# Expert inputs of a fused cross-attention and gated-expert kernel: masked copies and transposes in place of products with diagonals, with a new order of calls

## The chip, the cores and the metric

The kernel runs on one Trainium2 chip, on all eight of its cores at once. Each core takes four of the 32 sequences, 256 tokens, and computes everything for them by itself; nothing is exchanged between cores. The time is the device time of the slowest core, in microseconds (us).

## The reference, cut to what matters

For each sequence of 64 tokens with D = 256 columns:

```
# layer 0: attention to a memory, a gate, a norm
mp    = memory @ W_mem.T                                # 64 x 256
attn  = softmax(x @ mp.T / 16)
ctx   = attn @ mp
gate  = sigmoid(concat(x, ctx) @ W_gate.T + b)
x     = rms(x + gate * ctx) * norm_w                    # "fused" is x + gate * ctx
# layer 1: vm says for each token which of two experts (v, l) is its own
h     = rms(x) * ln_in
qkv   = where(vm, h @ v_qkv, h @ l_qkv)                 # 256 x 768 each
q, k  = rotary(q), rotary(k)
a     = causal attention, 16 heads of 16
x2    = x + where(vm, a @ v_dense, a @ l_dense)
cross = attention of (rms(x2) * ln_cross) @ cq_w on the memory, 16 heads of 8
x3    = x2 + cross @ cdense_w
m     = rms(x3) * ln_mlp
out   = x3 + where(vm, mlp_v(m), mlp_l(m))              # silu(m Wg) * (m Wu) @ Wd, inner 688
```

The choice between experts is made on the input of a product: row i of the input is multiplied by pick[e][i], which is 1 for the token's own expert and 0 for the other, and the two products are summed. The scale of the norm (one number for each token) is applied behind the products, its weight (one number for each column) ahead of them.

## The kernel before

**Tiles and engines.** A core's 256 tokens are two tiles of 128 (t = 0, 1), and nearly every step is one call for each tile. The large products take their operands as two parts, a rounded one (`_hi`) and the rest (`_lo`), and add three products: hi by hi, lo by hi, hi by lo. TensorE multiplies; ScalarE and VectorE move results out of PSUM, split them and do the elementwise work; GpSimd makes the low parts of most weights and the inverse square roots (`root`, `root_both`); SyncE's queue issues all loads.

**What sets the order.** Each engine has a list of calls written out by hand (TensorE's from `first_warm` to `down`, ScalarE's from `bias_high`/`wmt_out` to `split_h`, and so on) and runs it in that order; semaphores make a call wait for what it needs. There is no loop over tiles: a call that stands late in a list can't start before those ahead of it. `warm_start`, `warm_gate`, `warm_probs` and `warm_norm` are products of zeros (tile `idle`, 128x256) whose result nobody reads.

**Weights.** Fifteen chunks (0 to 3 qkv, 4 dense, 5 to 10 gate and up, 11 to 13 down, 14 the rest of down) go through `stage`, a ring of five slots. Chunk n takes slot n mod 5 and is loaded once the chunk before it in the slot has been split (`w_lo_r`). `split_chunk` (ScalarE) or `split_hi` (VectorE) rounds a chunk, `split_lo` (GpSimd; VectorE for chunks 0 to 3) makes its low part.

**The steps that the change touches.**
- Start: `x_tok` (transposes of x back to tokens), `wmt`, `q0_product`, `scores0`, the softmax `softmax0_and_picks` on VectorE (L618 to L638), which also makes `pick`; `gm_product` and `gate_x` for the gate; `positions` (L647 to L655, needs `gxf`), which makes a table index for the rotary angles.
- `context_gate(t)` ends the gate's product of tile t; `gate(t)` is its tanh (L379, ScalarE); `fuse(t)` makes the fused row `f` on VectorE (L662, L595).
- `diagonals(t)`: ScalarE copies the identity scaled by `pick` into `diag`, 128x128 for each expert. `fused_t(t)` multiplies the two column halves of `f` by both diagonals at once, 128x256 results, which gives the masked and transposed input of both experts in bank H(t).
- `split_ft` makes `t_hi` (ScalarE) and `t_lo` (VectorE) out of that bank, with the weight column as the scale.
- MLP: `add_cross(t)` makes x3; `x3_weigh(t)` multiplies it by the norm weight (L749, VectorE, the weight broadcast to all rows in `w_late`); `mi_high` (ScalarE) and `mi_low` (VectorE, L592) split it; `mlp_input_t(t)` multiplies both parts by the diagonals (bank G(t) and H(t)); `mi_high_out` (ScalarE) and `mi_low_out` (VectorE, L761) bring them to `t_hi` and `t_lo`, which `gate_up` reads: eight products of `t_hi`, then four of `t_lo`, for each third of the inner columns.
- `w_late` holds the cross attention's weights. `cross_q_weights` on GpSimd scales a part of it and so waits for its landing, with everything behind it in GpSimd's list.

Of the kernel before, what the change touches and what calls it, by code (L numbers as in the profile page):

```python
# [17 lines left out]
P = 128  # L18
# [25 lines left out]
AT_TRIG = AT_LN + 3 * KD  # L44
# [5 lines left out]
def build_program(nc, a, out):  # L50
    with ExitStack() as ctx:
# [14 lines left out]
        w_late = sb("w_late", [P, 2 * C + KD * C + 2 * D])  # L66
# [31 lines left out]
        mi_hi, mi_lo = sb("mi_hi", [P, NT, D], F32R), sb("mi_lo", [P, NT, D], F32R)  # L98
# [5 lines left out]
        diag = sb("diag", [P, NT, E, P], F32R)  # L104
# [4 lines left out]
        ln = fixed[:, AT_LN:AT_LN + 3 * KD].rearrange("p (n k) -> p n k", n=3)  # L109
# [27 lines left out]
        w_cdense, ln_mlp = w_late[:, at_cdense:at_cdense + D], w_late[:, at_cdense + D:]  # L137
# [75 lines left out]
        def down_chunk(n):  # L213
# [12 lines left out]
        mask_set, is1, pick_v, picks, half_r, diag_r = (  # L226
            sem(n) for n in "mask_set is1 pick_v picks half_r diag_r".split())
# [20 lines left out]
        mi_r, mi_hi_r, mi_lo_r, mit_hi_mm, mit_lo_mm, mit_hi_r, mit_lo_r = (  # L248
            sem(n) for n in "mi_r mi_hi_r mi_lo_r mit_hi_mm mit_lo_mm mit_hi_r mit_lo_r".split())
# [9 lines left out]
        def _(sp):  # L259
# [8 lines left out]
            sp.dma_start(w_gate_m, a["w_gate_m"]).then_inc(gate_m_in, 16)  # L268
            sp.dma_start(b_row[:, :], a["b_gate"]).then_inc(b_in, 16)
            sp.dma_start(gxf[:, :], a["gxf"]).then_inc(gxf_in, 16)  # L270
            load_chunk(0)
            load_chunk(1)
            load_chunk(2)
            load_chunk(3)
            sp.dma_start(norm0[:, :], a["norm0"]).then_inc(norm0_in, 16)
            load_chunk(5)
            load_chunk(4)
            load_chunk(7)
            sp.dma_start(w_late[:, :], a["w_late"]).then_inc(late_in, 16)
            load_chunk(6)  # L280
            load_chunk(10)
            load_chunk(8)
            load_chunk(9)
            load_chunk(14)
            load_chunk(12)
            load_chunk(13)
            load_chunk(11)
            for t in range(NT):
                sp.wait_ge(y_r, t + 1)
                sp.dma_start(out[t], y[:, t, :]).then_inc(stored, 16)  # L290
# [3 lines left out]
        def _(act):  # L294
# [184 lines left out]
            act.preload_act_table(ACT.Exp)  # L479
            wmt_out()  # L480
            q0_out()
            mask_tables()
            c_tok_out(0)
            bias_high()
            exp0()
            gm_out()
            c_tok_out(1)
# [3 lines left out]
            diagonals(0)  # L491
            diagonals(1)
            gate(0)
            gate(1)
            split_chunk(1)
            split_chunk(2)
            split_ft(0)
            split_ft(1)
            squares_f(0)
            trig_out()  # L500
            squares_g(0)
            squares_f(1)
            trig_scale(0)
            squares_g(1)
            values_out(0)
            residual(0)
            fill_vblk(0)
            trig_scale(1)
            split_chunk(5)
            q_out(0)  # L510
            split_chunk(4)
            values_out(1)
            fill_vblk(1)
            q_out(1)
            split_chunk(7)
            probs(0, 0, 0)
            probs(0, 0, 1)
            probs_t_out(0, 0, 0)
            probs(1, 0, 0)
            probs_t_out(0, 0, 1)  # L520
            probs(1, 0, 1)
# [976 lines left out]
```

## Time and profile before

| what | us |
|---|---|
| median of 3 runs | 85.02 (84.97 to 85.06) |
| the profiled execution | 85.09 |
| span of its slowest core, core 7 | 83.3 |
| spans of all cores | 81.8 to 83.3 |
| TensorE busy | 76.2 (92%) |
| ScalarE, VectorE, GpSimd busy | 48.4, 43.7, 31.2 |

The span is what the trace shows, from the first to the last instruction of one core; the difference of 1.8 us to the execution's time lies around it. A "busy" matmul is not always one at its full rate: ends of matmuls are modelled and overlap, so the step from one start to the next says more than the duration. In lines of the timeline a matmul of plain fp32 operands stands as two records. Each line of the chain of waits is one piece of the work that ended last, followed back from the end.

### The profile page before, as it was taken

How to read it: one execution, taken by the hardware profiler on the slowest of the kernel's cores; microseconds unless marked ns; L12 is line 12 of the kernel's file. 1: busy time of each engine (PE TensorE's matmuls, PEld its weight loads, DVE VectorE, ACT ScalarE, POOL GpSimd, SP SyncE). 2: the span in 40 equal slices, each digit the busy share in tenths (PEclk: the TensorE clock that was granted, in tenths of full speed). 3: DMA queues.
4: the chain of work that ended last, by engine and by line, in shares of the span. 5: the costliest groups of instructions: out<-in, count | busy, mean ns of one | idle time of the engine just before them, and what ended most of it. 6: DMA issues, size and time to landing. Idle time of an engine off the chain costs nothing.

```text
span 83.3 us, 1634 instructions; the slowest of 8 cores (81.8 to 83.3 us)
## 1 busy us (share of the span) xinstructions
PE 76.2 (92%) x615; PEld 62.0 (74%) x615; DVE 43.7 (52%) x118; ACT 48.4 (58%) x117; POOL 31.2 (37%) x36
## 2 busy tenths in 40 slices
PE   4979999999999979999969999888999999999960
PEld 4968864787979658788827687647898878887950
DVE  2000695999898944346772625492493046603720
ACT  6005949796389999988997588444566306103000
POOL 4600000004422999607309901993609920000000
PEclk9999999999999999999999999999999999999999
DMA  0888981490893039700280000006400000000011
GB/s 3 267 185 253 279 320 44 122 366 16 230 401 140 0 74 347 181 4 0 67 309 10 0 0 0 8 0 222 155 0 0 0 0 0 8 0 0 12 51 63
DMA packets 3321, 8.61 MB, mean 103 GB/s; under 512 B 369, under 2 KB 882, under 8 KB 3314
## 3 DMA queue, kind: packets, MB, share of 16 engines
q1 hardware_dynamic: 3314, 8.52, 32.1%
q8 instruction: 5, 0.08, 0.4%
q14 instruction: 2, 0.02, 0.1%
HBM read 8.25 MB, written 0.26 MB: 102 GB/s over the span
## 4 chain that ended last, share of the span: by engine, by line
PE 71%; ACT 11%; DVE 6%; DMA 5%; issue 3%; DVEq 0%
PE ps L939 61%; PE ps L1175 6%; DMA xw<-in_xw 5%; ACT vblk L296 3%; ACT ckblk L296 2%; DVE f L749 2%; PE ps L1270 1%; PE ps L1029 1%; DVE res L595 1%; ACT dense_hi L296 1%; ACT v_tok L296 1%; ACT q_t L296 1%; DVE top L707 1%; ACT sm L428 1%; DVE t_lo L761 1%
## 5 line engine op out<-in xcount | busy, mean ns | idle before, releaser
L859 POOL TENSOR_TENSOR gu_lo<-stage,gu_hi 128x1024 fp32r<-128x1024 f32 (+1 forms) x6 | 12.8, 2138 | 6.4 <-ACT gu_hi L296 6.4
L863 POOL TENSOR_TENSOR rms<-mean_sq,minus_half 128x1 f32<-128x1 f32 x6 | 3.6, 596 | 17.7 <-ACT sm L311 10.8
L939 PE MATMUL ps<-gu_hi,t_hi 128*128 128x512 f32 (+1 forms) x24 | 9.2, 383 | 0.0
L939 PE MATMUL ps<-gu_lo,t_hi 128*128 128x512 f32 (+1 forms) x24 | 8.9, 371 | 0.0
L939 PE MATMUL ps<-idle 128*128 128x256 f32 x31 | 7.0, 362 | 1.2 <-DVE idle L598 1.2
L859 POOL TENSOR_TENSOR down_lo<-stage,down_hi 128x1024 fp32r<-128x1024 f32 (+1 forms) x3 | 6.1, 2034 | 4.0 <-ACT down_hi L296 4.0
L707 DVE TENSOR_REDUCE top<-ps 128x8 fp32r<-128x512 f32 x8 | 5.2, 686 | 3.6 <-PE ps L939 3.6
L471 ACT ACTIVATE h<-ps,norm_half 128x256 f32<-128x256 f32 (+1 forms) x6 | 2.7, 452 | 7.4 <-PE ps L939 7.4
L939 PEld LDWEIGHTS ps<-idle 128*128 128x128 f32 x31 | 5.7, 251 | 1.4 <-DVE idle L598 1.2
L939 PE MATMUL ps<-gu_hi,t_lo 128*128 128x512 f32 (+1 forms) x24 | 6.1, 377 | 0.6 <-DVE t_lo L761 0.6
L592 DVE TENSOR_TENSOR h_lo<-ps,h_hi 128x256 fp32r<-128x256 f32 x6 | 2.4, 424 | 7.8 <-ACT h_hi L296 7.7
L939 PE MATMUL ps<-down_hi,h_hi 128*128 128x256 f32 (+1 forms) x18 | 5.8, 324 | 0.0
L939 PE MATMUL ps<-down_hi,h_lo 128*128 128x256 f32 (+1 forms) x18 | 5.7, 319 | 0.0
L296 ACT ACTIVATE gu_hi<-stage 128x1024 fp32r<-128x1024 f32 (+1 forms) x6 | 5.6, 960 | 0.0
L939 PE MATMUL ps<-qkv_hi,t_hi 128*128 128x512 f32 (+1 forms) x16 | 5.5, 347 | 0.0
L939 PEld LDWEIGHTS ps<-gu_hi,t_lo 128*128 128x128 f32 x24 | 4.3, 188 | 1.7 <-DVE t_lo L761 1.0
L939 PE MATMUL ps<-qkv_lo,t_hi 128*128 128x512 f32 (+1 forms) x16 | 5.4, 338 | 0.0
L1175 PE MATMUL ps<-ident,sm 128*128 128x128 f32 x32 | 5.1, 283 | 0.1
L296 ACT ACTIVATE sm<-ps 128x512 f32<-128x512 f32 x8 | 4.7, 598 | 0.9 <-PE ps L1175 0.8
L939 PEld LDWEIGHTS ps<-gu_hi,t_hi 128*128 128x128 f32 x24 | 4.5, 188 | 0.9 <-ACT t_hi L296 0.3
L939 PEld LDWEIGHTS ps<-gu_lo,t_hi 128*128 128x128 f32 x24 | 4.5, 188 | 0.6
L939 PE MATMUL ps<-down_lo,h_hi 128*128 128x256 f32 (+1 forms) x15 | 4.8, 318 | 0.0
(183 smaller groups left out, 186.1 us busy)
## 6 DMA issues: line engine op xcount, KB each, us to landing
stage<-in_w_gu SPq DMA_DIRECT2D x4, 512.0 KB, 5.2
stage<-in_w_qkv SPq DMA_DIRECT2D x4, 384.0 KB, 8.3
stage<-in_w_down SPq DMA_DIRECT2D x2, 512.0 KB, 4.2
stage<-in_w_gu SPq DMA_DIRECT2D x2, 352.0 KB, 3.6
stage<-in_w_dense SPq DMA_DIRECT2D x1, 512.0 KB, 5.4
w_late<-in_w_late SPq DMA_DIRECT2D x1, 512.0 KB, 6.7
xw<-in_xw SPq DMA_DIRECT2D x1, 384.0 KB, 4.2
gxf<-in_gxf SPq DMA_DIRECT2D x1, 313.0 KB, 5.6
```

The costliest lines, as they stand in the source:

```text
L296: return act.activation(out_, in_, ACT.Copy, scale=scale)
L428: act.activation(sm[:, t, c, :].rearrange("p (j n) -> p j n", j=2), half_banks(t, c), ACT.Exp, scale=float(HD) ** -0.5 if k == 0 else rms[ ...
L471: act.activation(h_part(t, j), ps[:, part_bank(t, j), 0:PARTS[j]], ACT.Tanh, scale=norm_half[:, t:t + 1]).then_inc(th_r, 1)
L592: return dve.tensor_tensor(out_, full, f32(hi_part), ALU.subtract)
L595: return dve.scalar_tensor_tensor(out=out_, in0=in0, scalar=factor, in1=in1, op0=ALU.mult, op1=ALU.add)
L707: dve.tensor_reduce(top[:, t, c, :].rearrange("p (j g) -> p j g", j=2), half_banks(t, c).rearrange("p j (g s) -> p j g s", s=S), AX_X, ALU ...
L749: dve.tensor_tensor(f[:, t, 0:D], res[:, t, 0:D], ln_mlp, ALU.mult).then_inc(mi_r, 1)
L761: dve.tensor_copy(t_lo[:, :, :, tile(t)], ps[:, H(t), :].rearrange("p (k e n) -> p k e n", k=KD, e=E)).then_inc(mit_lo_r, 1)
L859: pool.tensor_tensor(lo, stage[0:rows, n % RING, 0:cols], f32(hi), ALU.subtract).then_inc(w_lo_r[n % RING], 1)
L863: pool.tensor_tensor(rms[:, n, t:t + 1], mean_sq[:, n, t:t + 1], minus_half[:, :], ALU.pow).then_inc(rms_r[n], 1)
L939: return pe.matmul(o, lhs, rhs, start=start, stop=stop, skip_group_check=True)
L1175: last = pe.transpose(ps[:, SC(t, c), i * P:(i + 1) * P], sm[:, t, c, i * P:(i + 1) * P], ident[:, :])
```

## The change

It does four things.

1. The diagonals are gone. `fused_v(t)` (ScalarE) and `fused_l(t)` (VectorE) write `f` times `pick` of their expert into a new tile `masked`, and `fused_t(t)` transposes its four 128x128 blocks into bank H(t), expert l first. `by_expert_t` is the helper.
2. For the MLP `mlp_masked(t)` (ScalarE) writes both masked copies of x3, `mlp_input_t(t)` transposes the four blocks into bank G(t), and the norm weight is applied where the result is read: `mlp_high` (ScalarE) and `mlp_low` (VectorE) work on it with the weight column as their scale, in one step for each half of the columns. `x3_weigh`, `mi_high`, `mi_low` and their outputs are gone. The weight moves from `w_late` (512 KB to 384 KB) to `gxf` (two columns more).
3. `gate_up` waits for each half of `t_hi` by itself.
4. The lists of calls of all five engines, the queue of loads included, are written in another order. There are 33 idle products instead of 31: 16 instead of 14 ahead of the first transposes, and 17 behind them as before, in other places.

```diff
-            def diagonals(t):
-                act.wait_ge(picks, 1)
-                for e in range(E):
-                    last = copy(diag[:, t, e, :], ident[:, :], pick[:, e, t:t + 1])
-                last.then_inc(diag_r, 1)
+            def fused_v(t):
+                act.wait_ge(fused, t + 1)
+                act.wait_ge(picks, 1)
+                copy(masked[:, t, 0, :], f[:, t, 0:D], pick[:, 0, t:t + 1]).then_inc(f_v_r, 1)
...
-            def mi_high(t):
-                act.wait_ge(mi_r, t + 1)
-                copy(mi_hi[:, t, :], f[:, t, 0:D]).then_inc(mi_hi_r, 1)
-            def mi_high_out(t):
-                act.wait_ge(mit_hi_mm, t + 1)
-                copy(t_hi[:, :, :, tile(t)], ps[:, G(t), :].rearrange("p (k e n) -> p k e n", k=KD, e=E)
-                     ).then_inc(mit_hi_r, 1)
+            def mlp_masked(t):
+                act.wait_ge(x3_r, t + 1)
+                for e in range(E):
+                    copy(masked[:, t, e, :], res[:, t, 0:D], pick[:, e, t:t + 1]).then_inc(mi_r, 1)
+            def mlp_high(t):
+                act.wait_ge(mit_mm, t + 1)
+                for k in range(KD):
+                    copy(t_hi[:, k, :, tile(t)], ps[:, G(t), k * E * P:(k + 1) * E * P].rearrange("p (e n) -> p e n", e=E),
+                         ln[:, 3, k:k + 1]).then_inc(mit_hi_r, 1)
...
+            def by_expert_t(t, e, bank):
+                for k in range(KD):
+                    at = (k * E + e) * P
+                    last = pe.transpose(ps[:, bank, at:at + P], masked[:, t, e, k * P:(k + 1) * P], ident[:, :])
+                return last
             def fused_t(t):
-                pe.wait_ge(fused, t + 1)
-                pe.wait_ge(diag_r, t + 1)
-                for k in range(KD):
-                    last = mm(ps[:, H(t), k * E * P:(k + 1) * E * P], f[:, t, k * P:(k + 1) * P], f32(diag[:, t]))
-                last.then_inc(ft_mm, 1)
+                pe.wait_ge(am_r, t + 1)
+                pe.wait_ge(f_l_r, t + 1)
+                by_expert_t(t, 1, H(t))
+                pe.wait_ge(f_v_r, t + 1)
+                by_expert_t(t, 0, H(t)).then_inc(ft_mm, 1)
```

The start of VectorE's list:

```diff
-            softmax0_and_picks()
             bias_low()
             positions()
+            softmax0_and_picks()
             split_hi(0)
             split_lo(0)
+            split_hi(3)
+            split_lo(3)
             fuse(0)
+            fused_l(0)
```

A part of GpSimd's list, where `root(0, 0)` stood ahead of `root_both(0)` before:

```diff
+            root_both(0)
+            split_lo(4)
+            root_both(1)
+            cross_q_weights()
+            split_lo(7)
             root(0, 0)
```

**TensorE, from the transpose of layer 0's probabilities to the first qkv product.** `xw` holds x, `w_l` the gate's weights for the context, `am` the context, `c_tok` the memory. Before:

```order
L1055 MATMUL ps<-ident,p 128x128
L939 MATMUL ps<-gxf,xw 128x256
L939 MATMUL ps<-p,c_tok 128x64 x4
L939 MATMUL ps<-b_hi,ones_row 128x256
L939 MATMUL ps<-b_lo,ones_row 128x256
L939 MATMUL ps<-b_hi,ones_row 128x256
L939 MATMUL ps<-b_lo,ones_row 128x256
L939 MATMUL ps<-w_l,am 128x512 x2
L939 MATMUL ps<-gxf,onehot 128x32
L939 MATMUL ps<-idle 128x256 x5
L939 MATMUL ps<-diag,f 128x256 x4
L939 MATMUL ps<-qkv_hi,t_hi 128x512
```

After, from the first `context_gate` on (row 27 of TensorE's list):

```order
L935 MATMUL ps<-w_l,am 128x512
L935 MATMUL ps<-gxf,xw 128x256
L935 MATMUL ps<-idle 128x256
L935 MATMUL ps<-gxf,xw 128x256
L935 MATMUL ps<-b_hi,ones_row 128x256
L935 MATMUL ps<-b_lo,ones_row 128x256
L935 MATMUL ps<-idle 128x256
L935 MATMUL ps<-gxf,onehot 128x32
L935 MATMUL ps<-idle 128x256
L1077 MATMUL ps<-ident,masked 128x128 x4
L935 MATMUL ps<-w_l,am 128x512
L935 MATMUL ps<-qkv_hi,t_hi 128x512
```

Tile 1's gate products, which stood ahead of tile 0's context gate, now stand behind it; tile 0's input is transposed ahead of tile 1's context gate, and tile 1's (not shown) behind twelve of tile 0's qkv products.

**TensorE at the start of the MLP**, from the last cross attention products (`cvblk`) to the first low products of `gate_up(0, 0)`. Before:

```order
L939 MATMUL ps<-cvblk,sm 64x18 x16
L939 MATMUL ps<-idle 128x256 x2
L1231 MATMUL ps<-ident,cctx_n 128x128
L939 MATMUL ps<-diag,mi_hi 128x256 x2
L939 MATMUL ps<-diag,mi_lo 128x256 x2
L939 MATMUL ps<-w_late,cctx_t 128x256
L939 MATMUL ps<-gu_hi,t_hi 128x512
```

After:

```order
L935 MATMUL ps<-cvblk,sm 64x18 x16
L935 MATMUL ps<-idle 128x256
L1077 MATMUL ps<-ident,masked 128x128 x4
L1232 MATMUL ps<-ident,cctx_n 128x128
L935 MATMUL ps<-gu_hi,t_hi 128x512
L935 MATMUL ps<-gu_lo,t_hi 128x512
```

`cross_dense(1)` (`w_late,cctx_t`) has moved from ahead of `gate_up(0, 0)` to behind all twelve of its products, and `mlp_input_t(1)` from behind `gate_up(0, 0)` to behind `gate_up(0, 1)`.

**SyncE's queue of loads**, from the one behind the qkv chunks on, with what a load waits for. Before:

```order
L275 DMA norm<-in_norm 128x256
L264 DMA stage<-in_w_gu 128x1024 [waits w_lo_r0]
L264 DMA stage<-in_w_dense 128x1024
L264 DMA stage<-in_w_gu 128x1024 [waits w_lo_r2]
L279 DMA w_late<-in_w_late 128x1024
L264 DMA stage<-in_w_gu 128x1024 [waits w_lo_r1]
```

After:

```order
L274 DMA norm<-in_norm 128x256
L263 DMA stage<-in_w_dense 128x1024
L263 DMA stage<-in_w_gu 128x1024 [waits w_lo_r0]
L263 DMA stage<-in_w_gu 128x1024 [waits w_lo_r3]
L263 DMA stage<-in_w_gu 128x1024 [waits w_lo_r2]
L263 DMA stage<-in_w_gu 128x704 [waits w_lo_r4]
L280 DMA w_late<-in_w_late 128x768
L263 DMA stage<-in_w_gu 128x1024 [waits w_lo_r1]
```

The load of `w_late` now stands behind that of chunk 9, which waits until the low part of the dense weights (slot 4) is made. Ahead of these rows `gxf` and `w_gate_m` have changed places: `gxf` is issued one place earlier.

## Rows read from the trace of the kernel before

**Rows 1.** The page: busy time of the engines, and TensorE's granted clock in 40 slices.

```profile
PE 76.2 (92%) x615; PEld 62.0 (74%) x615; DVE 43.7 (52%) x118; ACT 48.4 (58%) x117; POOL 31.2 (37%) x36
...
PEclk9999999999999999999999999999999999999999
```

**Rows 2.** The chain of waits in order of time: start us, us, what.

```profile
0.73 4.25 DMA xw<-in_xw
...
32.26 0.44 PE ps L1175 x4
...
34.68 0.59 PE ps L1175 x4
...
54.35 1.44 DVE f L749
55.80 0.61 DVE t_lo L761
...
56.45 9.22 PE ps L939 x44
```

**Rows 3.** Timeline of TensorE, start: start us, us, engine, line, operation, [idle before].

```profile
5.02 1.11 PE L1029 MATMUL ps<-ident,xw 128*128 128x128 f32 x4 [0.49 <-DMA xw<-in_xw]
...
8.22 0.45 PE L939 MATMUL ps<-c_t,q 128*64 128x64 f32 x8
...
11.06 0.30 PE L1055 MATMUL ps<-ident,p 128*128 128x128 f32 x1
...
12.99 1.98 PE L939 MATMUL ps<-w_l,am 128*128 128x512 f32 x4
...
15.93 1.89 PE L939 MATMUL ps<-diag,f 128*128 128x256 f32 x8
17.52 0.53 PE L939 MATMUL ps<-qkv_hi,t_hi 128*128 128x512 f32 x1
```

**Rows 4.** Timeline of VectorE, start.

```profile
8.72 0.29 DVE L618 TENSOR_REDUCE top<-ps 128x2 f32<-128x128 f32 x1 [7.45 <-PE ps L939]
...
11.02 0.17 DVE L647 CAST pos_f<-gxf 64x64 f32<-64x64 int32 x1
...
11.93 0.28 DVE L655 TENSOR_SCALAR onehot<-pos_f,gxf 64x128 f32<-64x128 f32 x1
...
15.02 0.42 DVE L595 SCALAR_TENSOR_TENSOR f<-f,ps 128x256 f32<-128x256 f32 x1
```

**Rows 5.** Timeline of ScalarE: the first gate, a chunk's rounding, the MLP input's rounding.

```profile
14.15 0.38 ACT L379 ACTIVATE f<-ps 128x256 f32<-128x256 f32 x1
...
26.63 1.04 ACT L296 ACTIVATE dense_hi<-stage 128x1024 fp32r<-128x1024 f32 x1
...
51.63 0.42 ACT L296 ACTIVATE mi_hi<-f 128x256 fp32r<-128x256 f32 x1
```

**Rows 6.** Loads: queue, count, KB each, median us from issue to landing.

```profile
w_late<-in_w_late SPq DMA_DIRECT2D x1, 512.0 KB, 6.7
...
gxf<-in_gxf SPq DMA_DIRECT2D x1, 313.0 KB, 5.6
w_l<-in_w_gate_m SPq DMA_DIRECT2D x1, 256.0 KB, 4.2
```

**Rows 7.** Timeline of SyncE: the issue of gxf.

```profile
2.56 0.34 SPq L270 DMA_DIRECT2D gxf<-in_gxf  x1
```

**Rows 8.** Timeline of TensorE, later: first dense product, a cross attention step, an MLP product.

```profile
36.79 0.47 PE L939 MATMUL ps<-dense_hi,ctx_hi 128*128 128x512 f32 x1
...
48.31 0.49 PE L939 MATMUL ps<-top,minus_r 128*128 128x256 f32 x2
...
57.96 0.39 PE L939 MATMUL ps<-gu_hi,t_hi 128*128 128x512 f32 x1
```

**Rows 9.** Timeline of GpSimd: the low part of the dense weights.

```profile
30.11 2.35 POOL L859 TENSOR_TENSOR dense_lo<-stage,dense_hi 128x1024 fp32r<-128x1024 f32 x1
```

**Rows 10.** The page's groups of instructions: the idle products.

```profile
L939 PE MATMUL ps<-idle 128*128 128x256 f32 x31 | 7.0, 362 | 1.2 <-DVE idle L598 1.2
```

More of the change, by code:

```diff
@@ L43 @@
 AT_LN = 8
-AT_TRIG = AT_LN + 3 * KD
+AT_TRIG = AT_LN + 4 * KD
 AT_POS = AT_TRIG + 2 * HD
@@ L533, in _ @@
             cq_out(0)
-            split_chunk(8)
-            squares_x2(1)
-            x2_t_out(1)
-            probs(0, 1, 0)
-            cq_out(1)
-            probs(0, 1, 1)
-            probs_t_out(0, 1, 0)
-            probs_t_out(0, 1, 1)
+            squares_x2(0)
+            ctx_t_out(1)
+            split_chunk(9)
+            residual(1)
+            probs(0, 1, 0)
+            probs(0, 1, 1)
+            x2_t_out(1)
+            probs_t_out(0, 1, 0)
+            cq_out(1)
+            probs_t_out(0, 1, 1)
+            squares_x2(1)
             probs(1, 1, 0)
@@ L666, in fuse, with fused_l @@
                 weighted_sum(x, x, 0.5, ps[:, XT, t * D:(t + 1) * D]).then_inc(fused, 1)
+            def fused_l(t):
+                dve.wait_ge(fused, t + 1)
+                dve.wait_ge(picks, 1)
+                dve.tensor_scalar(masked[:, t, 1, :], f[:, t, 0:D], pick[:, 1, t:t + 1], None, ALU.mult).then_inc(f_l_r, 1)
             def weigh(t):
@@ L1308, in _ @@
             warm_start()
+            warm_start()
+            warm_start()
+            wmt()
             x_tok(0)
-            x_tok(1)
-            wmt()
             q0_product()
             warm_start()
+            ctx_tok()
             warm_start()
             warm_start()
+            scores0()
+            gate_x(0, 0)
+            gate_x(0, 1)
+            gm_product()
+            x_tok(1)
+            probs0_t()
             warm_start()
             warm_start()
-            ctx_tok()
@@ L1347, in _ @@
+            scores(0)
+            warm_gate()
             qkv_low(1)
-            queries_t(0)
-            mask(0)
+            less_top(0, 0, 0)
+            less_top(0, 0, 1)
             qkv_values(1)
-            scores(0)
+            probs_t(0, 0, 0)
+            probs_t(0, 0, 1)
             keys_t(1)
             queries_t(1)
+            values(0, 0, 0)
+            values(0, 0, 1)
             mask(1)
-            less_top(0, 0, 0)
             scores(1)
-            less_top(0, 0, 1)
@@ L1358, in _ @@
-            probs_t(0, 0, 0)
+            context_t(0)
+            ctx_kv()
             less_top(1, 0, 0)
-            probs_t(0, 0, 1)
             less_top(1, 0, 1)
-            values(0, 0, 0)
+            dense(0)
             probs_t(1, 0, 0)
-            values(0, 0, 1)
             probs_t(1, 0, 1)
+            cross_input_t(0)
             values(1, 0, 0)
-            context_t(0)
             values(1, 0, 1)
-            dense(0)
             warm_probs(1, 0)
+            cross_q(0)
@@ L1371, in _ @@
             warm_probs(1, 0)
             context_t(1)
-            ctx_kv()
-            cross_input_t(0)
+            cross_scores(0)
             dense(1)
-            cross_q(0)
-            cross_scores(0)
+            less_top(0, 1, 0)
+            less_top(0, 1, 1)
             cross_input_t(1)
-            less_top(0, 1, 0)
+            probs_t(0, 1, 0)
+            probs_t(0, 1, 1)
             cross_q(1)
-            less_top(0, 1, 1)
-            probs_t(0, 1, 0)
+            values(0, 1, 0)
```

260 lines of the change are left out of this document (115 added, 145 removed).

## The prediction

> **What bounds the kernel now.** I read the page first: TensorE is busy 92% of the span at full granted clock in every slice, the others for 37 to 58% [rows 1]. So only two things can change the time: less work on TensorE, or less time in which it stands or turns over zeros. The chain of waits, read next, shows where it stands. It begins with the load of xw, which nothing shortens, is mostly TensorE, and has one long detour late: VectorE multiplies x3 by the norm weight in a step that takes 1.44 us, then brings t_lo out in 0.61 us, and only then TensorE goes on, at 56.45 [rows 2]. TensorE's timeline gives the marks against which I lay the new order: `scores0` at 8.22, the probabilities' transpose at 11.06, the context gates at 12.99, the products with diagonals at 15.93, the first qkv product at 17.52 [rows 3], the first dense product at 36.79, the last `less_top` at 48.31, `gate_up(0, 1)` at 57.96 [rows 8]. Behind that last mark it runs without a gap to the end, and the change leaves that stretch's products as they are; so the question is how much earlier it comes.
>
> **Work taken away.** The products with diagonals take from 15.93 to 17.52, 1.6 us for both tiles [rows 3]. Four transposes of 128x128 take 0.44 us where a plain product follows, 0.59 us where small products of the attention follow [rows 2]. So each tile costs 0.44 instead of 0.8: 0.7 us less in all. In the MLP eight transposes stand where eight fp32r products stood; I count nothing for the exchange itself.
>
> **Part one, the start.** I lay the calls down in their new order, each with the step that it has in the timeline of before.
> - `x_tok(1)` leaves the stretch ahead of `q0_product`. All of `x_tok` took 1.11 us [rows 3]; half of it is 0.5. With two idle products fewer ahead of it `scores0` can start at about 7.5 instead of 8.22.
> - Against that `positions` now runs ahead of the softmax on VectorE. It takes from 11.02 to 12.21, 1.2 us [rows 4], and needs gxf. That was issued at 2.56 [rows 7] and took 5.6 us [rows 6], so 8.2. Now it is issued one place earlier, about 0.45 us, at 2.1, with 256 KB fewer ahead of it. Its flight lies between that of the load whose place it takes (4.2) and its own (5.6) [rows 6]: it lands between 6.3 and 7.7. I take 7.0, since loads of one queue have landed one behind the other. `positions` then ends at 8.2, when `scores0` has just brought the scores. With 7.7 it ends at 8.9, a little behind the 8.72 of before [rows 4]; both ends stay for the range (0.7 us).
> - Three gate products stood ahead of the probabilities' transpose; now two do, and `x_tok(1)`. The transpose comes at 10.2 instead of 11.06, and tile 0's context gate at 11.9 instead of 12.99 [rows 3].
> - `gate(0)` comes at 13.05 instead of 14.15 [rows 5]. `fuse(0)` ended at 15.44 (15.02 plus 0.42) [rows 4]; now at 14.3. VectorE has done chunks 0 and 3 by then.
> - Added: between `fuse(0)` and the transposes lie the masked copies, one on each engine side by side. The trace has no such copy; the nearest rows are the rounding of the same 128x256 tile on ScalarE, 0.42 [rows 5], and a VectorE step of that shape, 0.42 [rows 4]. Below nothing it can't be. I take 0.4. What was queued behind the waiting ScalarE (`split_chunk(2)`, then `split_ft(0)`) moves with it. TensorE has gate products of tile 1 and the table's product to do till 14.6, so little of the 0.4 is seen.
> - `fused_t(0)` at 14.7, then the second context gate (half of 1.98 [rows 3]) covers `split_ft(0)`; the first qkv product comes at 16.05 instead of 17.52. Tile 1's transposes are still owed (0.44), one idle product (0.12) is not. **Lead: 1.47 - 0.44 + 0.12 = 1.15 us.**
>
> **Part two, the self attention.** In the old order both tiles reach softmax together, and TensorE waits on ScalarE and VectorE in turn. In the new one tile 0 is a stage ahead: its scores, keys and softmax lie beside tile 1's qkv products. ScalarE is then busy without a pause from 23 to 37, and sets the pace: each rounding of a chunk is 1.04 us [rows 5] and stands in front of what follows it. Laid down call by call, tile 1's last `values` end at 36.8, just where the old order began `dense(0)` at 36.79 [rows 8], but `dense(0)` (1.45), `ctx_kv` (0.9) and tile 0's `cross_input_t` (0.2) are done by then. **Lead 2.5 us**, 1.35 more. Waits that I find there: 0.35 for `add_dense(0)`, 0.35 for the second fused row.
>
> **Part three, cross attention and MLP input.** The second `less_top` of tile 1 comes at 45.2 instead of 48.31 [rows 8], a lead of 3.1. Then the MLP input: before, x3 went through a multiply on VectorE, a rounding, a difference, two pairs of products and two copies. Now it goes through two masked copies (0.65), four transposes (0.44) and two half copies; the high part is there at 49.6, and the low part (two VectorE steps of 0.42 [rows 4]) at 50.7, well ahead of the eight products of t_hi. The wait for t_lo behind the 1.44 us multiply [rows 2] has nothing in its place; next latest is the masked copy itself. `cross_dense(1)` behind twelve products costs tile 1 nothing, as two whole thirds cover its chain. `gate_up(0, 1)` comes at 52.9 instead of 57.96; owed is `mlp_input_t(1)`, 0.44. **Lead 5.05 - 0.44 = 4.6 us.**
>
> **What I take back.** I laid transposes at 0.44 everywhere. Where small products follow they take 0.59 [rows 2], and this happens at five places in the new order: 5 x 0.15 = 0.75. **Sum: 4.6 - 0.75 = 3.85 us.** Against the profiled execution, 85.09, that is 81.2; the median is 0.07 below the execution, so 81.2 stands for both. Of the 3.85 us 0.7 are work; the rest are waits, which a hand-laid order tends to see too few of. So the range reaches further up than down.
>
> **The loads** move too. The dense chunk is issued at once and lands before ScalarE wants it. `w_late` now waits for the low part of the dense weights. GpSimd makes that in 2.35 us [rows 9], from 18.8 on by my laying; so w_late is issued at 21.5 and lands, with its old 6.7 us [rows 6], at 28.2. GpSimd stands in `cross_q_weights` till then, and behind it three low parts, `root(0, 0)` (31.1, wanted at 33.0) and `root(2, 0)` (wanted at 40.4). There are 1.9 us to spare; nothing is counted. The down chunks' low parts are done at 65.2, 1.7 ahead of `down(0)`.
>
> **The rivals.**
> - *The start gives nothing and the queues bind.* gxf lands at 7.7 or later, the softmax starts no earlier than before, and each engine change in parts two and three has a wait of some tenths that I don't see. For it: cores differ in when their loads land. Against it: TensorE's own list allowed the early mark. Then part one gives 0.4 and the rest half: 0.4 + (3.45 - 0.75) / 2 = 1.75, so 83.3.
> - *w_late late.* If its flight is 10 us rather than 6.7, the 1.9 us to spare are gone and 1.4 us fall on `residual(0)` and the cross attention's roots: 82.6. Flights of loads behind others are long in this trace; but less is in flight here than at the start.
> - *The lead is lost in the tail.* The down weights are not ready and `down(0)` waits: the lead is given back, 85. Against it: 1.7 us to spare.
>
> The Trainium skill, "TensorE: Matmul & The Clock Gate", part on PE-mode transposes, says that transposes don't count as busy for the clock as other products do, which speaks against an edit that puts 16 of them where products with diagonals stood. The trace of before has its attention stages full of transposes at full clock [rows 1], so it doesn't bear the rule out so far. By the rule the time would be the last rival's, without it the forecast's.
>
> **Chances.** Forecast, 80.2 to 82.3: 0.56. Queues bind, 82.3 to 84.4: 0.20. w_late: 0.10. Lead lost in the tail, within 0.2% (about what a measurement here can tell from no change): 0.04. Clock, slower: 0.10. Faster 0.86, same 0.04, slower 0.10. The range 80.0 to 84.4 leaves out the last two and a little at the bottom.
>
> **What would show it.** First `scores0` near 7.5 and first qkv product near 16.05; if it stands at 17, gxf or the masked copies are to blame, told apart by whether `positions` or `fuse(0)` is late. `dense(0)` before tile 1's `values`, both done at 36.8 to 37.5. No wait for t_lo. `gate_up(0, 1)` at 53 to 54. GpSimd's wait for w_late ending by 30. Wrong would make it: a granted clock under full, or a wait of over a microsecond on TensorE behind ScalarE between 23 and 45.

## The result, and the profile after

The changed kernel takes 85.59 us (median of 85.55 and 85.62, the first of them the profiled execution) against 85.04 before: ratio 1.0065, 95% interval 1.004 to 1.0089. It is slower by 0.65%; the forecast was 81.2 us. Two more of its runs, at 87.2 and 87.5, in which one core had a mean granted clock of 0.98, are left out, as are the slow runs of every version below.

The page of the changed kernel, busy time and granted clock:

```profile
span 83.8 us, 1646 instructions; the slowest of 8 cores (80.8 to 83.8 us)
...
PE 75.1 (90%) x617; PEld 60.9 (73%) x617; DVE 45.4 (54%) x118; ACT 48.5 (58%) x119; POOL 30.3 (36%) x36
...
PEclk9999999999999999999999999999999999999998
```

Beside [rows 1]: TensorE has 1.1 us less work, and the span is not shorter, so it waits more. The clock is full but for the last slice. The waits of TensorE, by what ended them (us in total, times, longest):

```profile
PE ps L935 <- ACT t_hi L295: 1.6, 2, 1.3
PE ps L935 <- DMA gxf<-in_gxf: 1.3, 1, 1.3
PE ps L935 <- DVE idle L598: 1.2, 1, 1.2
PE ps L1220 <- DVE res L595: 1.0, 2, 0.7
PE ps L1051 <- DVE p L638: 0.6, 1, 0.6
```

The wait for t_lo of [rows 2] is gone, as meant. In its place stand two waits of 1.3 us in the first 24 us. TensorE's timeline of the start, as in [rows 3]:

```profile
6.68 0.45 PE L935 MATMUL ps<-c_t,q 128*64 128x64 f32 x8
8.39 1.13 PE L935 MATMUL ps<-gxf,xw 128*128 128x256 f32 x4 [1.26 <-DMA gxf<-in_gxf]
...
11.46 0.33 PE L1051 MATMUL ps<-ident,p 128*128 128x128 f32 x1 [0.61 <-DVE p L638]
...
13.30 1.10 PE L935 MATMUL ps<-w_l,am 128*128 128x512 f32 x2
...
16.61 0.60 PE L1077 MATMUL ps<-ident,masked 128*128 128x128 f32 x4
...
17.77 0.53 PE L935 MATMUL ps<-qkv_hi,t_hi 128*128 128x512 f32 x1
...
24.02 0.50 PE L935 MATMUL ps<-qkv_hi,t_hi 128*128 128x512 f32 x1 [1.30 <-ACT t_hi L295]
```

`scores0` does come early (6.68 against 8.22), and the lead is gone at the next row: gxf lands at about 8.35. VectorE beside it, as in [rows 4]:

```profile
8.37 0.19 DVE L647 CAST pos_f<-gxf 64x64 f32<-64x64 int32 x1 [3.24 <-DMA gxf<-in_gxf]
...
9.61 0.28 DVE L618 TENSOR_REDUCE top<-ps 128x2 f32<-128x128 f32 x1
...
15.76 0.35 DVE L671 TENSOR_SCALAR masked<-f,pick 128x256 f32<-128x256 f32 x1
...
20.43 2.63 DVE L676 TENSOR_TENSOR res<-f,norm 128x256 f32<-128x256 f32 x1
```

`positions` waits for gxf, and the softmax behind it starts at 9.61, 0.9 later than before. The last row is the second wait's cause. The same multiply took 0.42 us for tile 0; for tile 1 it takes 2.63. ScalarE's squares, and `split_ft(1)` behind them, wait for it:

```profile
23.10 0.42 ACT L310 ACTIVATE sm<-res 128x256 f32<-128x256 f32 x1 [2.17 <-DVE res L676]
...
23.51 0.82 ACT L295 ACTIVATE t_hi<-ps,qkv_scale 128x256 fp32r<-128x256 f32 x2
```

GpSimd, beside the long multiply, on the same core:

```profile
20.40 2.38 POOL L855 TENSOR_TENSOR dense_lo<-stage,dense_hi 128x1024 fp32r<-128x1024 f32 x1
```

GpSimd's record starts 30 ns before VectorE's, and VectorE's step ends 0.28 us after GpSimd's. On core 4 of the same execution the two start as close together and it goes the other way (two rows of VectorE, the second of which reads PSUM; then GpSimd's):

```profile
19.28 0.42 DVE L676 TENSOR_TENSOR res<-f,norm 128x256 f32<-128x256 f32 x1
19.85 0.42 DVE L692 TENSOR_TENSOR sm<-ps,trig_s 128x256 f32<-128x256 f32 x1
```

```profile
19.26 2.71 POOL L855 TENSOR_TENSOR dense_lo<-stage,dense_hi 128x1024 fp32r<-128x1024 f32 x1
```

There the multiply keeps its 0.42 and GpSimd's step takes 0.33 longer; VectorE's next step runs beside it unhindered. The eight cores fall in two groups by this: on cores 0, 1, 5, 7 the multiply took about 2.65 us and the spans are 82.7 to 83.8; on 2, 3, 4, 6 it took 0.42, GpSimd 2.69 to 2.71, and the spans are 80.8 to 82.2. From the first qkv product to the last product of TensorE all four cores of the first group took 63.0 us and all four of the second 61.1 to 61.2: the long multiply (below: the block) costs 1.9 us. Core 4's first qkv product stands at 16.64, and tile 1's first row of 512 columns 4.82 behind it, where core 7 took 6.25:

```profile
21.46 0.40 PE L935 MATMUL ps<-qkv_hi,t_hi 128*128 128x512 f32 x1
```

The 1.44 us multiply of [rows 2] looks like the same thing: it ends at 55.79, 0.27 behind GpSimd's low part of gate weights, on the same core of the kernel before:

```profile
53.13 2.39 POOL L859 TENSOR_TENSOR gu_lo<-stage,gu_hi 128x1024 fp32r<-128x1024 f32 x1
```

The Trainium skill ("SBUF — State Buffer", Who interferes with whom) says that a VectorE instruction with two SBUF inputs contends with a GpSimd one that reads SBUF, and that the order of issue decides which of the two is blocked; the two groups of cores agree, though GpSimd's record starts 10 to 30 ns ahead in both, so the records don't show what decided between them.

The later marks as in [rows 8]: first dense product 36.61 (36.79 before), last `less_top` 49.83 (48.31), `gate_up(0, 1)`:

```profile
53.39 0.70 PE L1077 MATMUL ps<-ident,masked 128*128 128x128 f32 x4
...
54.65 0.50 PE L935 MATMUL ps<-gu_hi,t_hi 128*128 128x512 f32 x1 [0.34 <-ACT t_hi L295]
...
57.79 0.58 PE L935 MATMUL ps<-gu_hi,t_hi 128*128 128x512 f32 x1
```

So `gate_up(0, 1)` is 0.17 earlier than before, and tile 1's transposes (0.44) are still owed; TensorE's last product starts at 80.74, against 80.29 before.

### The profile page after: what moved, and what is told of

It is laid out like the page before. It is cut to its first block, busy times and chain, and to the rows that moved or that the text cites. A ratio compares the mean times of both kernels' runs of the same rounds, so it can differ in the third digit from the quotient of the medians.

```text
span 83.8 us, 1646 instructions; the slowest of 8 cores (80.8 to 83.8 us)
## 1 busy us (share of the span) xinstructions
PE 75.1 (90%) x617; PEld 60.9 (73%) x617; DVE 45.4 (54%) x118; ACT 48.5 (58%) x119; POOL 30.3 (36%) x36
## 4 chain that ended last, share of the span: by engine, by line
PE 62%; DVE 18%; DMA 7%; issue 4%; ACT 4%; SPq 1%; DVEq 0%; ACTq 0%
PE ps L935 53%; DMA gxf<-in_gxf 7%; DVE res L676 3%; PE ps L1176 3%; DVE res L595 2%; DVE qkv_lo L582 2%; DVE top L712 2%; PE ps L1266 1%; ACT masked L295 1%; PE ps L1220 1%; DVE cvblk L733 1%; DVE f L662 1%; ACT t_hi L295 1%; PE ps L1202 1%; PE ps L1130 1%
## 5 line engine op out<-in xcount | busy, mean ns | idle before, releaser
L935 PE MATMUL ps<-idle 128*128 128x256 f32 x33 | 8.8, 383 | 1.2 <-DVE idle L598 1.2
L935 PEld LDWEIGHTS ps<-idle 128*128 128x128 f32 x33 | 6.4, 258 | 1.6 <-DVE idle L598 1.2
L295 ACT ACTIVATE h_hi<-ps 128x256 fp32r<-128x256 f32 x6 | 2.2, 384 | 7.4 <-PE ps L935 3.7
L874 POOL TENSOR_SCALAR both<-mean_sq 128x1 f32<-128x1 f32 x2 | 0.5, 264 | 12.7 <-ACT sm L310 12.7
L935 PEld LDWEIGHTS ps<-qkv_hi,t_hi 128*128 128x128 f32 x16 | 3.0, 188 | 2.3 <-ACT t_hi L295 2.0
```

The costliest lines, as they stand in the source:

```text
L295: return act.activation(out_, in_, ACT.Copy, scale=scale)
L935: return pe.matmul(o, lhs, rhs, start=start, stop=stop, skip_group_check=True)
```

## The experiments

Times of a group share their runs of the kernel before: 85.24 for the first four, 85.00 for the next four, 85.14 for the last four. Versions of one group are compared by their times, versions of different groups by their ratios to the kernel before.

**The start moved back.** The theory then: what the reorder of the start costs is gxf and `positions` ahead of the softmax.

```diff
+ sp.dma_start(w_gate_m ...)      (ahead of b_row and gxf)
- bias_low() positions() softmax0_and_picks()
+ softmax0_and_picks() bias_low() positions()
- scores0() gate_x(0, 0) gate_x(0, 1) gm_product()
+ scores0() gm_product() gate_x(0, 0) gate_x(0, 1)
```

> The changed kernel with its start put back to the old order in three places: w_gate_m is loaded ahead of gxf, VectorE makes the softmax ahead of the positions, and TensorE runs gm_product ahead of tile 0's two gate_x. Theory (two causes, the late gxf being one): TensorE no longer stands 1.26 us for gxf, the probabilities' transpose comes near 10 instead of 11.46 us, the time is 84.2 (1.4 us below the changed kernel's 85.6). Rival (what stands behind sets the pace, the start is hidden by it): 85.4 to 85.7.

Measured 87.42 us (87.22 to 87.62), ratio 1.0247 (1.0196 to 1.0297): both expectations missed. The order of the steps on VectorE had shifted against GpSimd's, and now the masked copy of tile 1 met `dense_lo`, on all cores (rows of VectorE):

```profile
20.25 2.45 DVE L671 TENSOR_SCALAR masked<-f,pick 128x256 f32<-128x256 f32 x1
```

and of TensorE, which waits for it, and whose granted clock then falls:

```profile
22.85 0.63 PE L1077 MATMUL ps<-ident,masked 128*128 128x128 f32 x4 [2.17 <-DVE masked L671]
...
23.66 0.28 PE L935 MATMUL ps<-qkv_hi,t_hi 128*128 128x256 f32 x1
...
24.67 0.41 PE L935 MATMUL ps<-qkv_hi,t_hi 128*128 128x256 f32 x1
```

Products of 256 columns followed each other by 0.12 us until 23.9 and by 0.21 after it. Over windows (start:end, length, busy time of PE, PEld, DVE, ACT, POOL with instructions, PEclk, DMA share, GB/s) the granted clock is

```profile
20.00:23.00 3.00, 0.83 (x5) 0.38 (x5) 2.90 (x6) 0.73 (x3) 2.55 (x2) 1.00 0.45 161
23.00:27.50 4.50, 4.50 (x23) 4.00 (x23) 2.35 (x9) 2.36 (x8) 0.82 (x2) 0.62 0.68 193
```

0.83 us busy in three, then 1.2 GHz for most of the 4.5 us. Six of the eight cores fell so (0.62 to 0.77 in this window), two with the same wait did not. A one-input step is blocked like the two-input multiply, so it is not the kind of step alone that matters, but what it meets.

**The low split on GpSimd, one place later.**

```diff
- root_both(0) split_lo(4) root_both(1)
+ root_both(0) root_both(1) split_lo(4)
```

> The changed kernel with GpSimd's low part of the dense weights put behind root_both(1), so that it no longer runs beside VectorE's multiply by the norm (weigh(1)). Theory: that multiply took 2.63 us instead of 0.42 because both engines read two SBUF operands at once; apart, it takes 0.42 on every core, TensorE's wait of 1.3 us ahead of the first qkv product of tile 1 goes, the time is 84.2. Rival (the multiply waits for something else, a load or its input): it stays above 1 us, and the time at 85.6. Second rival: the later dense weights delay w_late and dense(0), 85.0.

84.99 us (84.64 to 85.88), ratio 0.9969 (0.9921 to 1.0017). The multiply is back at 0.42 on all cores:

```profile
20.85 0.42 DVE L676 TENSOR_TENSOR res<-f,norm 128x256 f32<-128x256 f32 x1
```

and tile 1's first qkv product doesn't wait. By the ratios that is 0.8 us below the changed kernel (0.6 by the times), where the block is worth 1.9. The rest is lost again: the dense chunk's stage is freed later, w_late is issued at 26.78 instead of 23.17, and gate chunk 6 comes behind it. ScalarE waits 1.70 us for that chunk at 34.34 on the slowest core. On the four cores with such a wait of 1.7 us it is 62.2 us from first qkv product to last product, on the three where it is at most 0.6 it is 61.1. So the forecast of 84.2 missed, and the second rival, 85.0 through a late w_late, came.

**Both.** The start's three calls back and the split later.

> Both edits of the two runs before. Theory (two separate causes, and the rest of the forecast's laying holds): their gains add, 82.8 or below. Rival (ScalarE's list sets the pace from 26 us on, so that an earlier start of tile 1 only waits longer there): 84 or more.

84.70 us, ratio 0.9931 (0.99 to 0.9961), 0.3 below the version before it: the theory (82.8) missed, and the rival, 84 or more, came. ScalarE waits 1.0 to 1.9 us for chunk 6 on six of the eight cores.

**The new arithmetic in the old order.** The kernel before, every call in its place, with masked copies and transposes for the expert inputs and the new MLP input.

```diff
- diagonals(0) diagonals(1) gate(0) gate(1) split_chunk(1) split_chunk(2)
+ gate(0) gate(1) fused_v(0) split_chunk(1) fused_v(1) split_chunk(2)
- squares_x3(0) mi_high(0) cctx_t_out(1) mi_high_out(0)
+ mlp_masked(0) squares_x3(0) cctx_t_out(1) mlp_high(0)
```

> The kernel before with its own order of calls and loads, but with masked copies and transposes in place of the diagonals, and the norm weight of the MLP applied behind the transposes; x3_weigh, mi_high and mi_low are gone. Theory: 0.7 us of TensorE's work at fused_t and the detour over the blocked multiply (1.44 us) at the MLP's input go, against 0.4 for the masked copies: 85.04 - 1.3 = 83.7. Rival (the copies' latency at both places eats the gain): 85.0. Second rival: slower by the copies alone, 85.4.

85.17 us, ratio 0.9986 (0.9967 to 1.0005): the rival's number came. On core 0 the first qkv product stands at 17.99, and TensorE waits ahead of it twice, for the masked copy and then for ScalarE's rounding of what the transposes brought:

```profile
16.84 0.63 PE L1077 MATMUL ps<-ident,masked 128*128 128x128 f32 x4 [0.55 <-DVE masked L752]
17.99 0.50 PE L935 MATMUL ps<-qkv_hi,t_hi 128*128 128x512 f32 x1 [0.53 <-ACT t_hi L295]
```

From `trig_product`, the product that precedes them and is free of the loads' lateness, to the first qkv product it is 3.40 us on the eight cores, against 2.62 before: 0.78 lost. The MLP input gives about that back.

**The early dense load.** Chunk 5 loaded ahead of the dense chunk, 4, in the version with both.

> The version with the start's three calls moved back and the low split on GpSimd put behind root_both(1), and in it the first dense chunk (chunk 5) loaded ahead of chunk 4. Theory (the early dense load of the changed kernel shares the DMA engines with the gate inputs and the first weights and slows them all): gxf lands at 8.8 or earlier instead of about 9.5 on the cores where it took 7 us, the first qkv product starts 0.3 to 0.7 earlier than 17.6, and the time is 84.0 to 84.4. Rival (their landing is set by their own flight and not by what is queued behind): gxf's flight stays within 0.3 of the version without it on the same cores and the time within 0.2 of its 84.7.

85.17 us (84.91 to 85.74), ratio 1.0038 (1.0003 to 1.0073), where 84.0 to 84.4 was expected. gxf's flight is 5.3 to 6.4 us instead of 5.2 to 7.1, and on the slowest core the first qkv product starts at 16.73 instead of 17.68; but the dense chunk lands late, and ScalarE's split of it stands ahead of tile 1's masked copy:

```profile
20.70 1.06 ACT L295 ACTIVATE dense_hi<-stage 128x1024 fp32r<-128x1024 f32 x1 [2.37 <-DMA stage<-in_w_dense]
21.66 0.49 ACT L295 ACTIVATE masked<-f,pick 128x256 f32<-128x256 f32 x1
```

On the slowest core, 3, TensorE waits 1.90 us for that copy, and its granted clock falls behind it (0.51 on average from 23 to 26 us), products of 256 columns 0.21 apart:

```profile
22.21 0.44 PE L1077 MATMUL ps<-ident,masked 128*128 128x128 f32 x2 [1.90 <-ACT masked L295]
...
24.18 0.41 PE L935 MATMUL ps<-qkv_lo,t_hi 128*128 128x256 f32 x1
24.39 0.41 PE L935 MATMUL ps<-qkv_hi,t_lo 128*128 128x256 f32 x1
```

That execution took 86.59 us and is not among those of the time above; the version after it waits for the same copy. Over the eight cores the wait for the copy is 0 to 1.9 us. The gain at the start was real on the late cores, the first qkv product starting at 16.31 to 17.05 over the cores against 15.89 to 17.70; by the ratios the whole is 0.9 us slower than the version it builds on, and the loss came in a place that the edit didn't touch.

**w_late and chunk 6 ahead of chunk 9,** on top.

> As the run with the dense chunk moved, and w_late and chunk 6 are loaded ahead of chunk 9. Theory (behind the start, ScalarE's wait of 1.5 us for chunk 6 holds its list, and with it TensorE's 0.2 to 0.5 us waits around the cross attention's contexts): that wait falls under 0.3 us, gate_up(0,1) starts 0.5 to 0.9 earlier, and the time is 0.5 to 0.9 below that run. Rival (the wait is slack that ScalarE has anyway): the wait goes and the time stays within 0.2.

84.82 us (84.64 to 85.41; 85.15 over all ten runs), ratio 0.9982 (0.9957 to 1.0007), 0.35 below the version it builds on (0.5 by the ratios), at intervals that overlap. ScalarE's wait for chunk 6 is gone. TensorE still waits 1.3 us for the masked copy.

**Idle products in the wait.** The version of the first experiment, and 16 `warm_gate()` ahead of `fused_t(1)`.

> The start alone moved back, where VectorE's masked copy of tile 1 took 2.45 us beside GpSimd's low split and TensorE waited 2.17 us, after which its granted clock fell to half for some 3 us on most cores; here 16 idle gate products stand in that wait. Theory (TensorE's idleness in that wait lets the clock fall): the copy still takes 2.45 us, the granted clock of the cores is 0.99 to 1.0 instead of 0.976 to 0.98, and the time is 1.0 to 1.5 below 87.4. Rival (the clock falls for another reason, or the idle products cost as much as they save): clock 0.98 again and 87.2 or more.

85.67 us (85.46 to 85.91), ratio 1.0069, mean clock 0.997 to 1.0 on every core of the profiled execution:

```profile
20.47 2.08 PE L935 MATMUL ps<-idle 128*128 128x256 f32 x16
22.86 0.63 PE L1077 MATMUL ps<-ident,masked 128*128 128x128 f32 x4 [0.31 <-DVE masked L671]
```

VectorE's copy still takes 2.49 us and the transposes start at 22.86 as in the run without them (22.85). What differs is the clock behind them. Over the two groups of runs the ratio goes from 1.0247 to 1.0069, and the slowest core's span from 85.6 to 84.1: about 1.5 us.

**The split of chunk 6 later on ScalarE.**

> As the run with w_late and chunk 6 ahead of chunk 9, and ScalarE's split of chunk 6 stands behind ctx_t_out(1) instead of ahead of ctx_t_out(0). Theory (ScalarE's list sets the pace of TensorE between the first scores of tile 1 and the first dense product): the waits of TensorE for ctx_hi and the squares there shrink by 0.4 to 0.9 and the time with them. Rival (the split only moves the same work between two waits): within 0.2 of that run.

85.30 us, ratio 1.0027 (0.9993 to 1.006), 0.5 above the version it is compared with (0.4 by the ratios), at intervals that overlap. Its slowest core had gxf's flight at 7.6 us and TensorE waiting 2.2 us for it, and behind that wait a granted clock of 0.50 from 12 to 15 us, so the profile says little of the split. The forecast gain of 0.4 or more isn't there; a smaller effect stays open.

**The dense split behind tile 1's copy,** on top of the version with w_late and chunk 6 moved.

```diff
- squares_f(0) split_chunk(4) fused_v(1) trig_scale(0) squares_g(1) split_ft(1) squares_f(1)
+ squares_f(0) fused_v(1) trig_scale(0) squares_g(1) split_ft(1) squares_f(1) split_chunk(4)
```

> As the run with w_late and chunk 6 ahead of chunk 9 (85.15 us), where TensorE waited 1.3 us (1.9 without those two moves) for ScalarE's masked copy of tile 1, which stood behind the split of the dense chunk, whose load landed at 20.5; here that split stands behind the squares of tile 1's residual. Theory (that in-order wait took back the 0.5 to 0.9 by which the start had gained): TensorE's wait for the masked copy goes, tile 1's first qkv product starts at 20.8 to 21.2 instead of 22.25, and the time is 84.0 to 84.4. Rival (the dense split is late for GpSimd and the first dense product then): 85 or more, with a new wait on dense_lo.

84.16 us (83.97 to 84.51), ratio 0.9891 (0.9858 to 0.9923): faster than the kernel before by 1.1%, and 0.8 below the version it builds on, by the ratios. TensorE's wait for the copy is gone on every core. ScalarE now does the copy first and the split in time that was free:

```profile
19.47 0.51 ACT L295 ACTIVATE masked<-f,pick 128x256 f32<-128x256 f32 x1 [0.74 <-DVE f L595]
...
22.10 1.06 ACT L295 ACTIVATE dense_hi<-stage 128x1024 fp32r<-128x1024 f32 x1
```

**gxf ahead of w_gate_m,** in that version, as the change has it.

> As the run with the dense split moved, but gxf is loaded ahead of w_gate_m, as in the changed kernel; the order of the calls stays as before. It tells the order of the loads from the order of the calls in the start. Theory (gxf's landing holds the gate's product, and the positions on VectorE ahead of the softmax cost what the changed kernel lost): gxf lands 0.3 to 0.8 earlier, first qkv 0.3 to 0.6 earlier, time 0.3 to 0.5 below that run. Rival (w_gate_m is then late for the gate's second product, and its delay is of the same size): within 0.2.

84.46 us, ratio 0.9919 (0.989 to 0.9948), 0.3 above the version with w_gate_m ahead, at intervals that overlap. gxf's flights are 4.0 to 6.9 us from an issue 0.45 earlier; w_gate_m's are 6.0 to 7.2, against 3.8 to 5.0, from one 0.9 later. On the slowest core:

```profile
9.70 1.13 PE L935 MATMUL ps<-w_l,xw 128*128 128x256 f32 x4 [2.56 <-DMA w_l<-in_w_gate_m]
```

The theory's gain of 0.3 to 0.5 isn't there. On this core the wait only changes its name, as the rival said; its time, within 0.2 of the other order, is neither borne out nor excluded.

**The MLP input alone,** in the kernel before.

> The kernel before with the new MLP input alone (masked copies of the residual transposed, norm weight on the way out of PSUM); the expert inputs keep the products by diagonals, and every call its place. Theory (both halves of the new arithmetic together gave 85.18, the masked copies at the start taking about 0.8 and the MLP input giving about 0.9 back): first qkv at 17.5, gate_up(0,1) 0.8 to 1.0 earlier than 57.96, time 84.1 to 84.4. Rival (the MLP input's gain is hidden by what waits behind it): 84.8 to 85.2.

84.18 us (83.83 to 84.42), ratio 0.9885 (0.9849 to 0.9921): the theory held. On ScalarE (timeline) the two masked copies, and the way out through the norm weight:

```profile
50.76 0.91 ACT L296 ACTIVATE masked<-res,pick 128x256 f32<-128x256 f32 x2 [0.28 <-DVE res L750]
...
52.85 0.84 ACT L296 ACTIVATE t_hi<-ps,gxf 128x256 fp32r<-128x256 f32 x2 [0.16 <-PE ps L1073]
```

and TensorE goes without a wait from the first product with gate weights into the next third:

```profile
53.38 0.51 PE L931 MATMUL ps<-gu_hi,t_hi 128*128 128x512 f32 x1
...
56.31 0.60 PE L1073 MATMUL ps<-ident,masked 128*128 128x128 f32 x4
56.66 0.48 PE L931 MATMUL ps<-gu_hi,t_hi 128*128 128x512 f32 x1
```

3.28 us between the first row of 512 columns and the next third's, where it was 4.24 (53.72 to 57.96).

**Diagonals again in the new order.**

> As the run with the dense split moved, but the expert inputs are multiplied by diagonals again (the four copies that make them stand ahead of gate(0) on ScalarE), the MLP input stays new. Theory (a masked copy of 0.4 to 0.5 stands between the fused input and its transposes, and the four products of 256 columns take 0.2 to 0.4 more than transposes): first qkv 0.2 to 0.4 earlier, no wait for a masked copy of tile 1, time 0.3 to 0.6 below that run. Rival (the masked copies are free once nothing blocks them): within 0.2 of it.

84.43 us (84.40 to 84.47), ratio 0.9917 (0.99 to 0.9935): 0.27 above the version with masked copies, at intervals that overlap. On its slowest core gxf's flight was 6.7 us, and TensorE waited 1.1 us for it. Marks behind that wait leave it out: from `trig_product` to tile 1's first row of 512 columns, mean of the eight cores, the masked copies take 7.28 us and the diagonals 7.52; to the last product 64.14 and 64.51. So the masked copies gain 0.2 to 0.4 us in this order, and the expected gain of the diagonals isn't there.

## Why the prediction was wrong

The forecast of 3.85 us was a chain of marks. This table has them, in us, as distances from mark to mark. Core 7 is the slowest of the changed kernel and one of the four with the long multiply; core 4 is one of the four without it; the last column is the slowest core of the best version in the new order (84.16).

| stretch | forecast | changed, core 7 | changed, core 4 | best version |
|---|---|---|---|---|
| start to first qkv product | 16.05 | 17.77 | 16.64 | 17.13 |
| to the end of tile 1's `values` | 20.75 | 22.98 | 21.17 | 21.94 |
| to the last `less_top` | 8.4 | 9.08 | 9.08 | 9.08 |
| to `gate_up(0, 1)` | 7.7 | 7.96 | 7.97 | 7.97 |

On core 7 the rows miss by 1.72, 2.23, 0.68 and 0.26, together 4.9; 0.75 of them had been taken back, which leaves 4.1 of the 4.4 by which the time is off. Two steps failed and make most of it: the landing of gxf, which the start was hung on, and a wait of 1.9 us put at nothing, that of VectorE's multiply beside GpSimd.

- **Part one, the start: failed.** The two idle products and `x_tok(1)` did make room (`scores0` at 6.68, earlier than the 7.5 forecast). gxf landed at 8.35, outside the 6.3 to 7.7 that was given; I took it that a load issued a place earlier lands earlier. Issued 0.46 us earlier it flew 6.2 us, and over the eight cores 5.7 on average against 5.6 before; what was gained in the queue was kept, no more, while the median flight of the qkv weights went from 8.3 to 9.1 us. `positions`, ahead of the softmax, turned that landing into a later `top`, 9.61 instead of 8.2, and the transpose of the probabilities came at 11.46 instead of 10.2: 1.26 of the 1.72. On core 4, where gxf flew 4.9 us, the transpose stands at 10.20 as forecast and the first qkv product at 16.64. So the mark depends on a load whose flight differs from core to core, and the slowest core has a late one. With gxf and w_gate_m exchanged, in the mended order, nothing shows that can be told from noise.
- **The masked copies: right in size, and hidden only in the new order.** 0.35 and 0.51 us against 0.4. In the old order they cost 0.8 us (0.78 on the eight cores' marks, 0.86 by the ratios of the two versions with the new MLP input); in the mended new order they gain 0.2 to 0.4.
- **The stretch to tile 1's qkv: a wait that I had no row for in mind, though I quoted one.** VectorE's multiply beside `dense_lo` put 1.30 us of wait on TensorE there, and 1.9 in all by the end of the kernel. Its mark was in [rows 2]: a multiply of 256 columns at 1.44 us, where such steps take 0.42. I read the 1.44 as a property of the step and not of what ran beside it, and so didn't ask which steps the new order would put beside GpSimd's 2.35 us. The four cores of the same execution that escaped it show the price. Without it the slowest core would be one of 82.2, and the time, by this estimate (82.2 and the 1.8 around a span), 84.0.
- **Part two, the self attention: near, where nothing blocks.** From the first qkv product to the end of tile 1's `values` it forecast 20.75 us. The four cores without the block took 21.12 to 21.17, 0.4 more, the blocked core 7 took 22.98. That is better than the waits of the old order alone allow. There this stretch, to `dense(0)`, took 19.27 us with waits of 0.78, and the new order has four transposes (0.36), `dense(0)` (1.40), `ctx_kv` (0.80) and `cross_input_t(0)` (0.36) more in it: 19.27 - 0.78 + 2.92 is 21.4 without any wait, and core 4 took 21.17 with 0.25 of waits. Grouped products account for most of the difference. The 64 products of `values` in four rows of 16, with other products in between, took 2.40 us of TensorE before; in two rows of 32 they take 2.11, and the products with the masks 1.24 instead of 1.40. Before and after:

```profile
32.85 0.66 PE L939 MATMUL ps<-vblk,sm 128*64 128x34 f32 x16
```

```profile
32.49 1.13 PE L935 MATMUL ps<-vblk,sm 128*64 128x34 f32 x32
```

- **Cross attention: 0.6 us of lead without a term.** Between tile 1's `values` and the last `less_top` the lead was to grow from 2.5 to 3.1, and no step is given for it. The stretch took 9.08 us in place of 8.4 in every column of the table, with 0.92 of waits on core 7, 0.71 of them for `res`.
- **Part three, the MLP input: held.** It was meant to take the wait for t_lo. Alone in the kernel before it gives 1.0 us (0.96 between the marks), and in the chain this stretch misses by 0.26 only. The take-back of 0.75 for transposes was of the right sign and too small.
- **The loads: w_late landed in time, as said** (issued 23.17 instead of 21.5, landed at 28.5), but only as long as nothing on GpSimd moved: with the low split a call later ScalarE waited 1.7 us for the chunk behind it.
- **The rivals.** "The start gives nothing and the queues bind" has the first half of what happened, gxf late, but at 83.3 it is still a gain; none of the rivals had a VectorE step held up by GpSimd. The clock's rival did not come in the profiled execution of the changed kernel. It came in the first experiment, behind a wait of 2.17 us, and went with idle products in that wait; on single cores it came behind waits of 1.90 and 2.2 us. The transposes of the attention run at full clock here as before, so the rule weighed in the prediction isn't borne out: it is idleness of TensorE ahead of it that the falls followed.

By parts, then: the MLP input alone gives 1.0 us. The masked copies cost 0.8 in the old order and gain a little in the new. The new order, once mended in GpSimd's, SyncE's and ScalarE's lists, ends at the same 84.2 as the old order with the MLP input; from first qkv product to last product both take 61.9 us, mean of the eight cores (62.8 before; 63.0 and 61.1 on the two groups of the changed kernel). As it was made, it is 1.5 us above the old order with the new MLP input. The block is worth 1.9 us where it falls, and by the estimate above 1.6 on the slowest core, so it alone can account for that; no version here was both free of the block and otherwise as the change had it, as moving the GpSimd call moved w_late too. How much the start gives or costs by itself stays open, since gxf's flight differs by up to 2.9 us between cores of one execution.

## What to carry to other kernels

When one VectorE step takes several times what its twins take, look at what GpSimd does beside it; then ask of every new order which short VectorE steps it puts next to long GpSimd ones, and compare the cores of one execution, since some may have escaped. Before laying out a new order for an engine that is busy 92% of the time, add up its waits in the stretch: with the work removed they are a first bound. It isn't a ceiling, as grouping small products can take work away (0.45 us here), but a forecast above it has to say where the rest comes from. A mark that hangs on a load is to be forecast for its late cores. A reorder should be tried with one call of each other engine moved as well, since 0.6 to 0.8 us hung here on the place of a single split.

## What the runs showed that I had not expected

- What the trace can hardly resolve decides over 2.2 us of VectorE and 1.9 us of the core. With starts 10 to 30 ns apart on all eight cores, VectorE's multiply took 2.63 to 2.65 us on four of them and 0.42 on the other four, where GpSimd's own step took 2.69 to 2.71 instead of 2.38 to 2.40. A VectorE step that read PSUM ran beside GpSimd's step in its usual 0.42.
- A masked copy with one SBUF input and one result in SBUF was blocked just so, for 2.45 us.
- After a wait of 2.17 us on TensorE the granted clock fell to its lower level for about 3 us on six cores and not on two; 16 idle products in the wait kept it at 1.0 and were worth about 1.5 us.
- The flight of one load of 314 KB varied from 4.0 to 7.6 us between cores and executions, with the same queue ahead of it give or take a place. In the profiled executions of ten of the twelve experiments the slowest core was one with the longest or second longest flight, so a gain at the start is seen only if it holds on all eight.
